# First stage of an adaptive-norm attention and integer FFN kernel: sums of value weights moved behind the first projections, six unread products in their place

**Trace summary.** One profiled execution on the slowest core, in us unless ns is written; L12 is line 12 of the kernel. 1 busy time (PEld: TensorE's weight loads), 2 busy tenths in 40 slices (PEclk: granted clock), 3 DMA queues, 4 the chain that ended last, 5 costly groups with the idle time before them and its releaser, 6 DMA issues.

```text
span 451.0 us, 7767 instructions
## 1 busy us (share of the span) xinstructions
PE 427.1 (95%) x2700; PEld 238.9 (53%) x2700; DVE 245.3 (54%) x566; ACT 294.8 (65%) x343; POOL 107.2 (24%) x114
## 2 busy tenths in 40 slices
PE   8986999899999999899999999999999999999975
PEld 7773555355545555455544555455545555554444
DVE  6645546544575447644675557654674555537225
ACT  3433488768775787567775776768667776578731
POOL 7176111301130124202340123202330123002201
PEclk9596899999999999999999999999999999999989
DMA  4399179505961299217941499218951399102021
GB/s 155 106 133 135 17 172 137 71 4 156 136 85 55 101 145 152 70 41 157 148 86 55 123 132 156 65 37 163 134 89 56 80 139 146 48 0 95 1 93 47
DMA packets 29326, 44.19 MB, mean 98 GB/s; under 512 B 3880, under 2 KB 15144, under 8 KB 29256
## 3 DMA queue, kind: packets, MB, share of 16 engines
q1 hardware_dynamic: 27040, 38.31, 49.3%
q0 software_dynamic: 1040, 3.70, 2.5%
q10 hardware_dynamic: 1200, 1.59, 2.3%
HBM read 14.17 MB, written 4.25 MB: 41 GB/s over the span
## 4 chain that ended last, share of the span: by engine, by line
PE 84%; DVE 7%; issue 2%; DMA 2%; ACT 2%; SPq 1%; POOL 0%; DVEq 0%; POOLq 0%
PE o_acc L1037 23%; PE scores L1023 16%; PE work L1088 11%; PE work L1065 9%; PE work L1000 8%; PE work L1162 5%; PE work L1076 3%; DMA k_stack<-parts 2%; PE work L1202 2%; ACT probs L529 2%; PE work L1334 1%; PE work L1176 1%; DVE o_t L767 1%; SPq L266 1%; DVE o_t L760 1%
## 5 line engine op out<-in xcount | busy, mean ns | idle before, releaser
L529 ACT ACTIVATE probs<-scores 128x1024 f32<-128x1024 f32 x256 | 247.8, 1024 | 101.7 <-PE scores L1023 101.7
L1037 PE MATMUL o_acc<-probs,v_aug 128*32 128x512 f32 x1024 | 123.3, 598 | 0.2 <-ACT probs L529 0.2
L1023 PE MATMUL scores<-q_stack,k_stack 50*128 50x512 f32 x512 | 95.7, 448 | 7.6 <-ACT probs L529 2.7
L410 POOL TENSOR_TENSOR squares<-parts 128x512 bf16<-128x512 f32 x30 | 31.3, 1042 | 219.3 <-ACT parts L513 219.3
L1023 PEld LDWEIGHTS scores<-q_stack,k_stack 50*128 50x128 f32 x512 | 39.2, 185 | 79.7 <-ACT probs L529 58.7
L1037 PEld LDWEIGHTS o_acc<-probs,v_aug 128*32 128x32 f32 x1024 | 26.6, 109 | 61.6 <-issue 56.7
L1088 PE MATMUL work<-vs_w,x_t 128*128 128x512 f32 x192 | 53.1, 421 | 0.0
L1065 PE MATMUL work<-x_t,qk_w 128*128 128x512 f32 x168 | 44.5, 406 | 0.2 <-DVEq L642 0.2
L1088 PEld LDWEIGHTS work<-vs_w,x_t 128*128 128x128 f32 x192 | 35.9, 197 | 13.4 <-issue 6.1
L671 DVE TENSOR_TENSOR v_aug<-work,rows 128x256 f32<-128x256 f32 x32 | 13.6, 425 | 47.5 <-PE work L1088 47.5
L418 POOL TENSOR_TENSOR res<-res,x_res 128x512 f32<-128x512 f32 x15 | 19.1, 1276 | 74.1 <-DVEq L796 74.1
(11 more groups left out here) (158 smaller groups left out, 434.5 us busy)
## 6 DMA issues: line engine op xcount, KB each, us to landing
q_stack<-parts SPq DMA_DIRECT2D x96, 128.0 KB, 6.3
k_stack<-parts SPq DMA_DIRECT2D x88, 128.0 KB, 7.7
x_res<-in_x_dram SPq DMA_DIRECT2D x8, 512.0 KB, 4.5
x_sb<-in_x_dram SPq DMA_DIRECT2D x7, 512.0 KB, 3.6
out_dram<-res POOLq DMA_DIRECT2D x7, 512.0 KB, 6.3
rows<-rows_dram SPq DMA_DIRECT2D x7, 384.0 KB, 3.3
rows<-in_cond_dram SPq DMA_DIRECT2D x8, 128.0 KB, 3.7
k_stack<-parts ACTq DMA_DIRECT2D x8, 128.0 KB, 9.9
```

The source lines that it names most:

```text
L410: nc.gpsimd.tensor_tensor(squares[:, n, :], parts[:, n, 0, :], parts[:, n, 0, :], ALU.mult).then_inc(squares_ready, 1)
L529: nc.scalar.activation(probs[:, r % RING, pair:pair + 2, :], scores[:, pair:pair + 2, :], ACT.Exp).then_inc(exp_done, 1)
L1023: last = nc.tensor.matmul(scores[:, 2 * (u % 2) + e, :], k_stack[top:top + ROWS, t % 2, 2 * g + u % 2, kt * P:(kt + 1) * P], q_stack[top:t ...
L1037: last = nc.tensor.matmul(o_acc[DV * j:DV * (j + 1), :], v_aug[:, kt, 4 * g + j, :], probs[:, r % RING, j, :], start=(kt == 0), stop=(kt = ...
```

**Starting point.**

- median of 3 runs: 452.48 us
- profiled execution, its own time: 452.78 us
- span in the profile: 451.0 us
- TensorE matmul busy: 427.1 us (95%)
- ScalarE busy: 294.8 us (65%)
- VectorE busy: 245.3 us (54%)
- mean granted clock of TensorE: 0.973 of full speed

**Computes.**

```python
x = x * s1[:, None, :]                     # s1, s2: halves of the condition
x = (x - mean(x)) * rsqrt(var(x) + 1e-5)
dcoef(w, s) = rsqrt(einsum('oi,bi->bo', w**2, s**2) + 1e-8)
q = heads(x @ q_weight.T * dcoef(q_weight, s1))
k = heads(x @ k_weight.T * dcoef(k_weight, s1))
v = x @ v_weight.T * dcoef(v_weight, s1) * s2
out = softmax(q @ k.T * d**-0.5) @ heads(v)
out = out @ w_weight.T * dcoef(w_weight, s2) + v @ u_weight.T * dcoef(u_weight, s2)
result = x_in + int8_matmul(out, rhs)      # rows of out, columns of rhs scaled by their largest value
```

**Modification.** The sums over the value weights' squares move from ahead of the first two projections to behind them, next to the other two sums of the same bank. Where they stood, `keep_clock` makes six products of 128x128 constants in that bank; nothing reads them, and the sums write over them.

```diff
             bank = claim("sums", 0, 1)
-            summed(bank, WV, 0)
+            keep_clock(bank, 6)
             projected("q", 0, 0)
             projected("k", 0, 0)
+            summed(bank, WV, 0)
             summed(bank, WW, 1)
             summed(bank, WU, 2).then_inc(work_ready, 1)
             projected("q", 0, 1)
```

**Outcome.** New time over old: 0.9975, so close to no change.

The changed kernel takes 451.10 us, the median of 20 executions (449.69 to 452.90); the kernel before, beside it, 452.21 us (451.51 to 453.42). The ratio is 0.9975, with a 95% interval from 0.9963 to 0.9987: about 1.1 us faster. Repeated beside other executions of the kernel before, the change gave 0.9973 (0.9960 to 0.9985).

A forecast was written before the change was run, and what follows sets the result against it. The prediction took the first stage to be bound by the query projection and its volume-limited copies: fillers start it 1.0 us later, an earlier full clock leaves about 0.25 us, which passes to the end: 452.7 us, within 451.6 to 453.5.

The forecast's parts named there:

- The end of the stage: First stage: copies into the stacks follow the query projection; the last key copy the first scores need comes at 36.45 us.
- in the shadow of a wait: Before the first projections: value-weight sums of 1.71 us lay almost wholly within the feature transposes' wait; removing them frees nothing.
- The fillers: Six wide products where the sums stood: 3.0 us at half clock, 15.7 to 18.7, starting the query projection 1.0 us later.
- the clock rises between 19 and 21.7 us: TensorE in the first stage: fillers begin gapless wide work 2 us earlier, so full clock returns before the earlier 23.7 us.
- the queries end at 20.9: First query projection: ends between 20.3 and 21.5 us, taken as 20.9 against 20.65, later by about 0.25 us.
- the kernel takes 452.7 us: Whole kernel: the query projection's shift of 0.25 us passes through the copies to the end; within 0.2% 0.60, slower 0.22.
- The strongest way to the other side: First stage: transposes count with the fillers, clock up by 17 us, query projection ends 1.3 us earlier; 451.2 us.
- the faster side: Whole kernel: the outcome that the change makes it faster, given a chance of 0.18.

**Why the prediction was wrong.**

The main cause of the gain of 1.1 us: with the wide products ahead of them, the first six query products run at TensorE's full clock in more executions. In the kernel before they met the half clock in both traces taken of it (2.94 and 2.91 us). In the changed kernel they ran wholly at full clock in one trace (1.68 us) and from their middle on in the other (2.06 us). In the execution with 1.68 us the queries were ready 0.73 us earlier than before, and the first scores came 1.16 us earlier; the other 0.43 us were gained on the way of the copies. That the full clock comes in more executions is read from the times. With the wide products left out and the move kept, the kernel took 452.56 us against 452.58 before; with twelve instead of six it took 450.86 us against 452.59, and none of its executions went over 451.00 us.

How the products act on the clock is not shown. In the trace with 1.68 us the clock rose at 14.9 us, 0.6 us before the first of them, so there they can only have kept it up, through a wait of 1.2 us. In the other trace of the changed kernel it rose at 19.7 us, behind them. Without them it was once up, and fell 0.07 us after the queries had begun; with products of 8 columns in their place it fell 1.15 us after.

When the first query products end, ScalarE takes the high part of the queries; the copies into the stacks follow, and the first scores wait for them. This link from the query projection to the end holds over eight traces (all columns in us, the first two from the start of the span):

| kernel of the trace | high part of queries starts | first scores | last output products take | span |
|---|---|---|---|---|
| before | 20.68 | 36.59 | 3.52 | 451.0 |
| before, another execution | 20.62 | 36.59 | 1.99 | 450.7 |
| changed | 20.91 | 36.49 | 3.60 | 451.1 |
| changed, another execution | 19.95 | 35.43 | 1.99 | 449.1 |
| sums moved, no products | 21.22 | 36.75 | 1.99 | 451.2 |
| sums moved, six narrow products | 19.92 | 35.92 | 3.68 | 450.2 |
| changed, six more wide products | 19.33 | 34.92 | 1.99 | 449.1 |
| six wide products, sums not moved | 20.14 | 36.04 | 3.58 | 450.6 |

From the second column to the third it is 15.5 to 16.0 us, the time of the copies; from there to the end of the span 413.7 to 414.6 us. The spread of these 0.9 us is nearly as large as the gain, and the fourth column shows a part of it. In four of the traces the clock falls to half once more near the end, while TensorE makes the last output products. From the timelines and the stretches of the first trace of the kernel before, then of the second of the changed one:

```profile
436.38 3.52 PE L1176 MATMUL work<-w_demod,o_t 128*128 128x256 f32 x8 [0.47 <-ACT o_t L582]
438.00:440.00 2.00, 2.00 (x7) 0.50 0.00 0
...
435.26 1.99 PE L1176 MATMUL work<-w_demod,o_t 128*128 128x256 f32 x8 [0.47 <-ACT o_t L582]
438.00:440.00 2.00, 2.00 (x19) 1.00 0.00 0
```

From the start of these products to that of the last products of all it is 9.03 to 9.28 us with the half clock and 8.33 us without. So of the 1.9 us between the spans of these two traces 1.16 us lie before the first scores and 0.7 us in this last part. Between the two traces without the late half clock, 450.7 us before and 449.1 us after, 1.16 of 1.6 us lie before the first scores. Whether the change has a part in how often the late half clock comes is not known: it came in one of two traces of either kernel.

Point by point:

- *The end of the stage is set by the query projection, the issue of its copies and their volume.* Right to about half a microsecond, as the table shows.
- *The sums lay in the shadow of a wait, and moving them away frees nothing.* Not contradicted: moved alone they gave a ratio of 0.9992 (0.9980 to 1.0005). A small gain is not excluded, as the copies took 15.5 to 15.6 us in four of the five traces with the sums moved and 15.9 to 16.0 us in the three others; why is open. With wide products beside them they do cost: left in place behind the six, they stood on the chain for 0.79 us.
- *The fillers cost 3.0 us at half clock and hold the queries back by 1.0 us; the clock rises between 19 and 21.7 us; the queries end at 20.9.* In the profiled execution of the changed kernel the numbers came out: 2.77 us, a start 1.1 us later, full clock from about 19.7, the high part at 20.91. The start is luck, though: 0.8 us of it came from features that were late in this execution, 0.3 us from the products.
- *So the kernel takes 452.7 us, with a range down to 451.6.* This step failed: it took the history of the clock in one profiled execution, at half from 13.4 us on, for that of every execution. Another trace of the same kernel before has the clock up until 17.75 us. In the changed kernel it was up from 14.9 us in one trace and from 19.7 in the other. The executions of the changed kernel spread from 449.69 to 452.90 us: the 452.7 us forecast is one end of that spread, and its middle lies 1.6 us lower.
- *The strongest way to the other side: clock up by 17 us, queries from 17.8 to 19.3, 451.2 us.* This is what happened in one trace: up at 14.9, queries from 18.25 to 19.93, 450.95 us. The path was seen, but that its 451.2 us lies next to the median of 451.10 is in part luck: the queries were ready 0.7 us earlier, not 1.3, as they began later, and the rest came from the copies and the end of the kernel. And the chance of 0.18 for the faster side was taken from a single trace.

Why it pays although the clock was sometimes up before: in the kernel before, a mean clock above 0.978 went with no shorter times. Of 35 executions, the 16 with 0.979 to 0.982 took 451.49 to 453.39 us and the 15 with 0.976 to 0.978 took 451.77 to 453.92 us; the four with less took 452.96 to 453.35 us. Where the clock was seen up, it fell at 17.75 us, after narrow sums, a pause of 1.42 us and the start of the queries. In the changed kernel, the nine executions with 0.983 or 0.984 take 449.69 to 450.89 us and the three with 0.976 take 452.54 to 452.90 us. The mean clock counts the late half clock as well, so it does not say by itself in which stage an execution was faster.

The Trainium skill, "TensorE: Matmul & The Clock Gate", section "What's actually happening", says that the chip's watch on TensorE does not start anew with a kernel, so that the point at which the clock changes moves from run to run. The traces agree that it moves: a fall at 13.4 in one and at 17.75 us in another of the same kernel. The page gives about half a microsecond for this, and these falls lie 4.3 us apart. By that rule alone one trace of the clock should not have carried the sum.

What stays open: how many of all executions have the queries at full clock, as only the profiled ones show it; how much of the 1.1 us the late half clock has; and whether narrow products would do a part of the work. With six of 8 columns in the place of the wide ones the kernel took 451.98 us, ratio 0.9984 (0.9970 to 0.9999), too near to both sides to tell.

**What to carry to other kernels.**

Where the clock of TensorE changes near a short chain that sets the end of a stage, read it from several executions: their times and mean clocks side by side show whether one trace stands for all. Before a difference of two traces is put down to one stage, see where else in them the clock fell (here 0.7 us at the far end). Unread wide products ahead of such a chain can pay if they fit into a wait; work that nothing in the chain needs, as the sums here, is better put behind it, where it cannot stand on the chain (0.79 us in the trace with the products and without the move). Price the products at both clocks, since at half clock they are long enough to hold back what they should help (here 2.77 against 1.50 us).

**What the runs showed of the hardware.**

The granted clock of one kernel was not the same in two executions: before the first projection it was 0.50 from 13.4 us on in one trace and 1.00 until 17.75 us in another. It also fell inside busy stretches: with the narrow products at about 19.05 us, over a microsecond after dense projections had begun at 17.90, behind a pause at 17 us; with twelve wide products at about 22.97 us, while the moved sums ran and 5.3 us after TensorE had begun to work without a pause. The mean clock of an execution says little about its time by itself: 0.982 went with 452.54 us in the kernel before and with 450.86 to 451.00 us in the one with twelve products. It matters which instructions the half clock falls upon.
